# Full-height bias rows, one wait ahead of the decoder's scan, and a prologue with banks and code of its own

## The edit

The bias rows `bpart` become 128 rows high, with zeros below the three that hold the bias, and every bias product uses all 128. In the decoder the forget product and ScalarE's gates count up one semaphore, and the scan waits once for twice the step's number. The six embeddings of the prologue no longer go through the loop's helper but through `lead`, one on each engine: all six gathers are issued from the start into six row buffers (the loop uses the first two of them later), the transposes alternate between PSUM banks that the recurrence uses only later, ScalarE and VectorE take four transposed blocks in one instruction in place of two and three, the preparation of the bias rows and of the weights moves to earlier turns, and the loads of the decoder's weights wait for a gather to land.

```diff
-        bpart = sb("bpart", [PARTS, NB * P], BF16)
+        bpart = sb("bpart", [P, NB * P], BF16)
...
-        rows = sb("rows", [P, 2, GK])
+        rows = sb("rows", [P, LEAD, GK])
...
+        lead_t = (pA, z_f[0])
+        lead_t4 = (z_igo[0][0], z_igo[1][0])
+        lead_x = z_igo[1][1]
+        lead_row = (2, 3, 4, 5, 0, 1)
...
                     sp.dma_start(raw[q * D:(q + 1) * D, j, :], w).then_inc(s_lstm, 16)
+            sp.wait_ge(s_rows[lead_row[LEAD - 1]], 16)
...
-            pool.wait_ge(s_idx, 3)
-            for c, col in enumerate((0, NCH - 1)):
-                nc.gpsimd.indirect_dma_start(rows[:, c, :], None, table, bass.IndirectOffsetOnAxis(ap=idx[:, col:col + 1], axis=0)).then_inc(s_rows[c], 16)
             nc.gpsimd.memset(ident[:], 0.0).then_inc(s_const, 1)
             pool.wait_ge(s_const, 1)
             nc.gpsimd.affine_select(out=ident[:], in_=ident[:], compare_op=ALU.not_equal, fill=1.0, base=0,
                                     pattern=[[-1, P]], channel_multiplier=1).then_inc(s_const, 1)
-            nc.gpsimd.memset(halfneg[:], -0.5).then_inc(s_const, 1)
+            nc.gpsimd.memset(bpart[:], 0.0).then_inc(s_clear, 1)
             pool.wait_ge(s_const, 2)
             nc.gpsimd.tensor_copy(identb[:], ident[:]).then_inc(s_identb, 1)
+            def gather(k):
+                chunk = k // 2 if k % 2 == 0 else NCH - 1 - k // 2
+                nc.gpsimd.indirect_dma_start(rows[:, lead_row[k], :], None, table,
+                                             bass.IndirectOffsetOnAxis(ap=idx[:, chunk:chunk + 1], axis=0)).then_inc(s_rows[lead_row[k]], 16)
+            pool.wait_ge(s_idx, 3)
+            gather(0)
+            gather(1)
+            nc.gpsimd.memset(halfneg[:], -0.5).then_inc(s_const, 1)
+            gather(2)
+            gather(3)
             nc.gpsimd.tensor_copy(ident16[:], ident[:]).then_inc(s_const, 1)
             nc.gpsimd.memset(xT[:, 0:P], 0.0).then_inc(s_const, 1)
             nc.gpsimd.memset(xT[:, (NCH + 1) * P:], 0.0).then_inc(s_const, 1)
             nc.gpsimd.memset(ones[:], 1.0).then_inc(s_const, 1)
+            gather(4)
+            gather(5)
+            pool.wait_ge(s_const, 7)
             def wait_apart(count, n):
...
-                    nc.gpsimd.tensor_copy(idx_c[:, q:q + 1], idx[:, bass.ds(chunk, 1)]).then_inc(e_idx, 1)
-                    wait_apart(e_idx, j + LEAD + 1)
+                    nc.gpsimd.tensor_copy(idx_c[:, q:q + 1], idx[:, bass.ds(chunk, 1)]).then_inc(e_idx, 3 * SEED if isinstance(j, int) and j == -2 else SEED)
+                    wait_apart(e_idx, SEED * (j + 5))
                     pool.wait_ge(e_tr, SEED * (j + 7))
...
-                        act.wait_ge(e_lo, c + SEED * 6 + SEED // 2)
+                        act.wait_ge(e_lo, c + SEED // 2)
                         nc.scalar.activation(rT_hi[:, q, 2 * P:4 * P], pA[:, 2 * P:4 * P], ACT.Copy, scale=SX).then_inc(e_hi, SEED // 2)
                 if n:
...
+            def lead_high(j):
+                act.wait_ge(e_xn32, SEED * (j + 5))
+                nc.scalar.activation(xn[:, 0:D], xn32[:], ACT.Copy).then_inc(e_xnhi, SEED)
+            def lead(j):
+                q = j % 2
+                act.wait_ge(e_t4, SEED * (j + 7))
+                if j > 1 - LEAD:
+                    act.wait_ge(e_conv, SEED * (j + 5))
+                nc.scalar.activation(rT_hi[0:D, q, 4 * P:5 * P], lead_t4[q][0:D, 0:P], ACT.Copy, scale=SX).then_inc(e_hi4, SEED)
+                act.wait_ge(e_tr, SEED * (j + 7))
+                nc.scalar.activation(rT_hi[:, q, 0:4 * P], lead_t[q][:], ACT.Copy, scale=SX).then_inc(e_hi, SEED)
+                if j == -LEAD:
+                    act.wait_ge(s_row, 1)
+                    act.wait_ge(s_clear, 1)
+                    for k in range(3):
+                        nc.scalar.activation(bpart[0:PARTS, k * 4 * P:(k + 1) * 4 * P], b_rows[k][0:PARTS, :], ACT.Copy).then_inc(s_bpart, 1)
+                if 1 - LEAD <= j <= 4 - LEAD:
+                    k = (UF, UB, WF, WB)[j + LEAD - 1]
+                    act.wait_ge(s_lstm, 16 * 6)
+                    nc.scalar.activation(hi[:, k, :], raw[:, k, :], ACT.Copy, scale=S / HS if k in (UF, UB) else S).then_inc(s_whi, 1)
+                if j >= -3:
+                    lead_high(j - 1)
+                if j >= -4:
+                    col = ((NCH - 3) * D - j // 2 * D) if q else j // 2 * D + 2 * D
+                    act.wait_ge(e_hx, SEED * (j + 5))
+                    nc.scalar.activation(h1[:].rearrange("p c d -> p (c d)")[:, col:col + D], hx[:], ACT.Copy).then_inc(e_h1, SEED)
+                if j >= -3:
+                    col = j // 2 * P + 3 * P if q else (NCH - 1) * P - j // 2 * P
+                    act.wait_ge(e_xnT, SEED * (j + 4))
+                    nc.scalar.activation(xT[:, col:col + P], lead_x[:, 0:P // 2].bitcast(F16), ACT.Copy).then_inc(e_xT, SEED)
             for j in range(-LEAD, 0):
-                for h in range(8):
-                    embed(h, j // 2 * STEPS, j % 2, True, j >= -4, j >= -3)
-                if j == -4:
-
-                    act.wait_ge(s_lstm, 16 * 6)
-                    act.wait_ge(s_row, 1)
-                    for k in range(3):
-                        nc.scalar.activation(bpart[:, k * 4 * P:(k + 1) * 4 * P], b_rows[k][0:PARTS, :], ACT.Copy).then_inc(s_bpart, 1)
-                    for k in (UF, UB, WF, WB):
-                        nc.scalar.activation(hi[:, k, :], raw[:, k, :], ACT.Copy, scale=S / HS if k in (UF, UB) else S).then_inc(s_whi, 1)
+                lead(j)
+            lead_high(-1)
             gates(0, 0)
             with act.Fori(0, T // 2 - 4 * STEPS, STEPS) as i:
...
-                        act_step(0, s, dzi, dzf, daf, dai, dao, i * STEPS + s + 1)
+                        act_step(0, s, dzi, dzf, daf, dready, dao, i * STEPS + s + 1)
                     if first and s == 7:
...
-            mm(z, bpart[:, (4 * d + r) * H:(4 * d + r + 1) * H], ones[0:PARTS, 0:SEED * B], start=r in (0, 3))
+            mm(z, bpart[:, (4 * d + r) * H:(4 * d + r + 1) * H], ones[:, 0:SEED * B], start=r in (0, 3))
             mm(z, hi[:, WF + d, cols], x)
...
+            def products(q, last_, dst):
+                for m, k in PRODUCTS:
+                    rows_k = D if m == NK - 1 else P
+                    last = mm(dst, (rT_hi[:, q, :], rT_hi[:, q, :], rT_lo[:, q, :])[k][0:rows_k, m * P:(m + 1) * P],
+                              (cw_hi, cw_lo, cw_hi)[k][0:rows_k, m, :], start=(m, k) == (0, 0))
+                last.then_inc(last_, SEED)
+            def lead(j):
+                q = j % 2
+                buf = lead_row[j + LEAD]
+                pe.wait_ge(s_rows[buf], 16)
+                if j >= 2 - LEAD:
+                    pe.wait_ge(e_split, SEED * (j + 5))
+                nc.tensor.transpose(lead_t4[q][0:D, 0:P], rows[:, buf, (NK - 1) * P:GK], ident[:]).then_inc(e_t4, SEED)
+                for m in range(NK - 1):
+                    tr = nc.tensor.transpose(lead_t[q][:, m * P:(m + 1) * P], rows[:, buf, m * P:(m + 1) * P], ident[:])
+                tr.then_inc(e_tr, SEED)
+                if j >= 1 - LEAD:
+                    pe.wait_ge(e_split, SEED * (j + 6))
+                    if j >= -4:
+                        pe.wait_ge(e_hx, SEED * (j + 5))
+                    products(1 - q, e_conv, pB[:, 2 * P:2 * P + D])
+                if j >= -3:
+                    pe.wait_ge(e_xn, SEED * (j + 4))
+                    if j > -3:
+                        pe.wait_ge(e_xT, SEED * (j + 3))
+                    nc.tensor.transpose(lead_x[:, 0:P // 2].bitcast(F16), xn[:], ident16[:]).then_inc(e_xnT, SEED)
...
             pe.wait_ge(s_const, 2)
             for j in range(-LEAD, 0):
-                if j == -4:
+                if j == 1 - LEAD:
                     pe.wait_ge(s_col, 5)
                     pe.wait_ge(s_identb, 1)
                     for k in range(NB):
                         row = nc.tensor.matmul(b_rows[k // 4][0:PARTS, k % 4 * P:(k % 4 + 1) * P], bcol3[:, k, :], identb[:],
                                                start=True, stop=True, skip_group_check=True)
                     row.then_inc(s_row, 1)
-                if j == -5:
                     pe.wait_ge(s_cw, 4)
                 if j == -3:
                     pe.wait_ge(s_const, 4)
-                for h in range(8):
-                    embed(h, j // 2, j % 2, True, j >= -5, j >= -3)
+                    pe.wait_ge(s_bpart, 3)
...
             pe.wait_ge(s_prep, PREP)
-            pe.wait_ge(s_bpart, 3)
             pe.wait_ge(s_const, 7)
+            pe.wait_ge(e_split, SEED * LEAD)
+            pe.wait_ge(e_xT, SEED * 2)
             for d in range(2):
                 for g in range(4 if d == 0 else 3):
                     seed_input(d, g, 0, P if d == 0 else NCH * P + SEED * B)
+            pe.wait_ge(e_xT, SEED * 3)
             with pe.Fori(0, NCH // 2 - 4) as i:
                 pair(i, True, (True, True), (True, True))
...
```

(72 more changed lines are left out.)

## The computation

```python
x = clip(ids[16, 512] + (-4..4)); h = einsum('btkh,ohk->bto', emb[x], W) + b        # D = 64
xn = layernorm(h)
# two LSTMs of width 128, one forward and one backward, over the 512 positions
#   z = xn_t @ W + h @ U + b;  i,f,o = sigmoid; g = tanh;  c = f*c + i*g;  h = o*tanh(c)
latent = concat(last h of forward, last h of backward)
dec = LSTM(latent repeated 512 times)            # a third LSTM, 512 steps, all its h kept
h = h + dec @ Wo + bo
h = h + moe(layernorm(h))     # router 64-32-6, top 2 of 6 experts, each 64-64-64-64 with biases b1, b2, b3
```

## The kernel as it stood

| | us |
|---|---|
| median of 3 runs (lowest, highest) | 1910.31 (1910.23, 1910.49) |
| the profiled execution, its time | 1909.55 |
| its span in the trace | 1907.6 |
| busy: TensorE, VectorE, ScalarE, GpSimd | 1740.3, 1413.7, 1106.9, 255.0 |
| start of the first seed's bias product (end of the prologue) | 35.1 |
| start of the encoder's last bias product | 993.8 |
| ring without embedding, from 701.47: scan, tanh 701.72, hidden 701.97, second hidden 702.06, forget 702.15, low 702.26, next scan | 702.36 |
| decoder: forget product starts, lasts; scan starts | 1500.83, 0.17; 1501.06 |
| decoder: second hidden product starts, lasts; its low part starts | 1499.95, 0.17; 1500.16 |

### Its profile

How to read it: one execution, slowest core, us unless ns; L and a number is a source line. 1 busy time by engine, 2 the same in 40 slices (tenths; PEclk the granted TensorE clock), 3 DMA queues, 4 the chain that set the end, 5 groups by cost and what they waited for, 6 DMA issues and landing times.

```text
span 1907.6 us, 78486 instructions
## 1 busy us (share of the span) xinstructions
PE 1740.3 (91%) x25213; PEld 1403.5 (74%) x25213; DVE 1413.7 (74%) x9964; ACT 1106.9 (58%) x8726; POOL 255.0 (13%) x340
## 2 busy tenths in 40 slices
PE   5999999999999999999997888888888888888887
PEld 4888888888877777777775666666666666666665
DVE  5888888888876666666666777777777777777776
ACT  4777777777766655665554444444444444444443
POOL 3222222222000000000001111111111111111111
DMA  3111111111000000000000000000000000000000
GB/s 107 38 37 37 37 37 37 37 37 37 9 2 0 0 0 0 0 0 0 0 1 2 3 2 2 3 2 3 2 3 2 2 3 2 3 2 2 3 2 4
DMA packets 17738, 23.82 MB, mean 12 GB/s; under 512 B 12709, under 2 KB 12710, under 8 KB 17702
## 3 DMA queue, kind: packets, MB, share of 16 engines
q0 software_dynamic: 5120, 18.88, 3.5%
q1 hardware_dynamic: 12582, 4.50, 1.0%
HBM read 21.27 MB, written 2.10 MB: 12 GB/s over the span
## 4 chain that ended last, share of the span: by engine, by line
PE 34%; issue 28%; DVE 22%; ACT 8%; POOL 7%; DMA 0%; POOLq 0%; DVEq 0%; ACTq 0%
PE z_igo_b L502 10%; PE z_igo_f L502 9%; POOL ex L347 6%; ACT tcf L371 4%; DVE hhif L852 4%; PE pA L573 3%; DVE csb L847 3%; DVE csf L847 3%; ACT tcb L371 3%; PE z_f_f L502 3%; PE pB L502 3%; DVE h32b L854 2%; PE z_f_b L502 2%; DVE gfcf L841 2%; POOL rstd L345 2%
## 5 line engine op out<-in xcount | busy, mean ns | idle before, releaser
L502 PEld LDWEIGHTS z_igo_f<-hhif,hi 128*128 128x128 f16 x3072 | 242.8, 108 | 171.6 <-DVE hhif L852 135.3
L363 ACT ACTIVATE gff<-z_f_f 128x16 f32<-128x16 f32 x1024 | 187.2, 183 | 310.3 <-PE z_f_f L502 300.5
L502 PE MATMUL z_igo_f<-hhif,hi 128*128 128x16 f16 x3072 | 315.2, 183 | 50.2 <-DVE hhif L852 40.1
L502 PE MATMUL z_igo_f<-hhif,lo 128*128 128x16 f16 x3072 | 287.9, 174 | 0.0
L852 DVE SCALAR_TENSOR_TENSOR hhif<-gof,tcf 128x16 f16<-128x16 f32 x1024 | 178.5, 174 | 125.7 <-ACT tcf L371 98.1
L502 PEld LDWEIGHTS z_igo_f<-hhif,lo 128*128 128x128 f16 x3072 | 237.5, 111 | 9.4
L502 PE MATMUL z_igo_f<-hlof,hi 128*128 128x16 f16 x3072 | 233.5, 174 | 0.0
L841 DVE TENSOR_TENSOR gfcf<-gff,z_f_b 128x16 f32<-128x16 f32 x512 | 88.1, 172 | 160.2 <-ACT gff L363 153.6
L367 ACT ACTIVATE gof<-z_igo_f 128x16 f32<-128x16 f32 x1024 | 194.6, 190 | 0.0
L859 DVE TENSOR_TENSOR hlof<-h32f,hhif 128x16 f16<-128x16 f32 x1024 | 178.9, 175 | 17.4
L502 PE MATMUL z_f_f<-hlof,hi 128*128 128x16 f16 x1024 | 191.4, 187 | 0.0
(11 more groups left out here) (209 smaller groups left out, 6217.3 us busy)
## 6 DMA issues: line engine op xcount, KB each, us to landing
out_h<-yout SPq DMA_DIRECT2D x64, 32.0 KB
rows<-in_table,idx_c POOLq DMA_INDIRECT x62, 3.5
raw<-in_L_attn_Wd SPq DMA_DIRECT2D x2, 256.0 KB
raw<-in_L_attn_Uf SPq DMA_DIRECT2D x1, 256.0 KB, 2.9
raw<-in_L_attn_Ub SPq DMA_DIRECT2D x1, 256.0 KB, 4.1
raw<-in_L_attn_Wf SPq DMA_DIRECT2D x2, 128.0 KB, 5.1
raw<-in_L_attn_Wb SPq DMA_DIRECT2D x2, 128.0 KB, 5.4
raw<-in_L_attn_Ud SPq DMA_DIRECT2D x1, 256.0 KB
```

Source lines behind the costliest of these rows:

```text
L363: a.activation(gf[d][:], z_f[d][:, k * B:(k + 1) * B], ACT.Sigmoid, scale=1 / S).then_inc(af_, 1)
L502: return nc.tensor.matmul(o, l, r, start=start, stop=True, skip_group_check=True)
```

## Timing with the edit

Change in run time: -3.7%.

The kernel takes 1840.24 us (median of 4 runs, 1840.22 to 1840.46) against 1910.39 us before: ratio 0.9633, 95% interval 0.9616 to 0.965. The profiled execution took 1840.46 us, with a span of 1838.6 us, 69.0 us shorter than that of before.

The account below looks back on a forecast made before the run. Bounds: TensorE in the encoder with embedding, the VectorE-ScalarE ring without, one serial chain in the decoder. Savings of 37 (encoder) + 23 (decoder bias products) + 8 (single wait) + 7 (prologue) = 75 us give 1835 us, range 1806 to 1868.

Parts of the forecast that it names:

- drains of TensorE: Encoder seeds: each change of product height drains TensorE, about 0.08 + 0.11 = 0.19 us per seed, removed by full-height rows.
- at least 0.09 us: Encoder seed: the three-row bias product starts at least this long after the recurrent products ahead should have been fed.
- The strongest case against: Gap belongs to bfloat16, seeds save nothing; gathers cost 4 us, doubled count 0.01 us x 512; 1919 us; slower: 0.02.
- Encoder with embedding: Encoder while chunks are embedded: bound by TensorE, 1.99 us a step falls to 1.83, saving 0.16 x 235 = 37 us.
- the ring of VectorE and ScalarE: Encoder loop of scan, tanh, hidden, forget, scan: 0.885 us a half step, binding at 1.77 us a step without embedding.
- Encoder without embedding: Encoder steps without embedding, 1.77 us each: bound by VectorE and ScalarE, so TensorE's saving is idle there.
- Decoder, bias products: Two bias products per decoder chunk: 0.33 and 0.17 us idle weight loading; 0.37 x 63 = 23 us saved.
- Decoder, single wait: Decoder scan after its forget product: one wait starts it 0.04 us after, not 0.06; 0.015 x 512 = 8 us.
- Prologue: Six opening turns, 35 us: alternate banks, whole-row copies and early gathers make it 28 us, saving 7 us.

## Review

### Why the prediction was right, and which step of it failed

**What made the kernel faster.** The main cause is the height of the bias products: put alone into the kernel before, full-height rows took it from 1909.9 to 1846.9 us, 63 of the 70 us; with three rows put back alone, the changed kernel took 1894.4 us in place of 1840.2. In each of the encoder's 1024 seeds and twice per chunk of the decoder a product of three rows stood between products of 128. (A seed is the bias product and the two input products that open a gate's sums.) The three-row product started 0.16 us after the start of a group of three recurrent products where it now starts after 0.08 us, and the product behind it 0.16 us later where it is now 0.03 us: the two changes of height cost 0.08 + 0.13 = 0.21 us a seed. The forecast read 0.08 + 0.11 = 0.19 us a seed off the starts of neighbouring products, as drains of TensorE, and that held but for the 0.02 us. (Its "at least 0.09 us" for the first of the two doesn't fit its own sum; 0.08 is right.)

**Height or data type.** The strongest case against was that the gap belonged to the bfloat16 product. It did not: the product is bfloat16 in every kernel, and the gap goes with the rows. The traces hold a second case of it, in float16. The last three of each embedding's 15 products have 64 rows. In the changed kernel the first of them starts 0.18 us after a product of 128 rows, where products of one height stand 0.05 us apart:

```profile
267.78 0.24 PE L547 MATMUL pB<-cw_lo,rT_hi 128*128 128x64 f16 x1
267.83 0.24 PE L547 MATMUL pB<-cw_hi,rT_lo 128*128 128x64 f16 x1
268.01 0.23 PE L547 MATMUL pB<-cw_hi,rT_hi 64*128 64x64 f16 x1
268.06 0.24 PE L547 MATMUL pB<-cw_lo,rT_hi 64*128 64x64 f16 x1
```

These switches are in the kernel before as well, and the change leaves them. What the forecast called height is narrower: products of 96 rows gave 1838.6 us and no gap, of 64 rows 1899.4 us and both gaps. (Both are single runs.)
**Encoder with embedding.** Forecast: TensorE is the bound at 1.99 us a step; the saving shows until the ring of VectorE and ScalarE (scan, tanh, hidden, forget: 1.77 us) binds; embedding copies hold it at 1.83 us; 37 us in all (0.16 us x 235 steps, which is rather 38). Measured: 1.82 us a step and 36.7 us over the encoder. The chain of 200 to 400 us was TensorE alone before and is the ring of VectorE and ScalarE after.

The reason given for the last 0.05 us a step held only in part. They aren't spread over the copies. Of the 16 half steps of eight steps 13 take 0.89 to 0.90 us in the changed kernel, two take 0.94, and one takes 1.11, as it did before the change (means of the scans' distances over 25 chunks). That one is the half step in which the encoder's loop turns:

```profile
320.12 0.23 DVE L954 TENSOR_TENSOR_SCAN csf<-gif,gfcf 128x32 f32<-128x32 f32 x1
...
320.38 0.22 DVE L873 SCALAR_TENSOR_TENSOR hx<-pB,convb 128x64 f32<-128x64 f32 x1
320.85 0.18 DVE L959 SCALAR_TENSOR_TENSOR hhif<-gof,tcf 128x16 f16<-128x16 f32 x1 [0.25 <-ACT tcf L390]
...
321.23 0.22 DVE L954 TENSOR_TENSOR_SCAN csb<-gib,gfcb 128x32 f32<-128x32 f32 x1
```

The hidden product starts 0.73 us after the scan, where it is 0.50 us elsewhere; between the scan and the hidden product the trace has the loop's branch and register arithmetic of VectorE's sequencer, and VectorE is idle for 0.25 us. The 0.22 us that the half step is longer are most of the 0.35 us per eight steps above the ring. The stage without embedding turns its loop as often and has no such half step (0.89 us in all), so I take it that both are needed, the loop's turn and the embedding's work on VectorE; no run moved that work. The forecast's 1.83 us came out close partly by luck.

**Encoder without embedding.** Forecast: TensorE's saving is idle. So it was: half steps of 0.89 us (from scan to scan) before and after, while TensorE's busy share fell from 100% to 84%.

**Decoder, bias products.** Forecast: of 0.50 us of idle weight loading per chunk 0.37 us reach the end, 23 us. In the kernel before with full height alone the second step of a chunk went from 2.067 to 1.685 us: 0.382 us x the 62 chunks that have both products = 23.7 us. Right.

**Decoder, single wait: this step failed.** Forecast: the scan starts 0.015 us earlier in 512 steps, 8 us. Locally that was so, and a little more: from the end of the forget product to the scan it went from 54 to 34 ns. Beside three rows it gave 6.3 us. Beside full-height rows it gave nothing: with two waits put back alone the kernel took 1838.3 us, and the change has 1840.2 us, with overlapping intervals of their ratios (0.9613 to 0.964 and 0.9616 to 0.965). Seven steps of a chunk win 0.07 us together and the second loses 0.084 us: there VectorE's `y = proj + h` starts 0.11 us later, 1.18 us in place of 1.07 after the chunk's first scan, and the forget product and the scan follow late. TensorE's projection, which `y` reads, is no rival cause: its last product starts some 0.24 us before that scan in both. With three rows `y` is as late (1.19 us), but this is hidden, since TensorE holds that step at 2.067 us either way; take the drain away and VectorE's sequencer is the next bound. The forecast named a cost of the doubled count only in its case against. What its sum missed is that the single wait for 2n swaps a wait instruction for register arithmetic, and that two savings aimed at one step aren't a sum. The lists of instructions show the swap (in the whole program VectorE has 488 `ALU_OP` more and 512 waits fewer), and chunk 2, the same work ahead of the loop without register arithmetic, shows that the delay is not there without it: `y` starts 0.96 us after the scan with one wait and with two, and the single wait makes the step shorter, 1.67 us against 1.69. Which of the loop's register instructions delays `y` stays open; in the loop a single wait without the doubled count wasn't tried.

**Prologue.** Forecast 7 us; alone it gave 9.1 us (1901.1 us against 1910.2). Direction right, size a little low: six turns in 17.3 us from the first transpose (8.7) to the first seed (26.0), where it was 27.1 us (8.0 to 35.1). Which of its parts (banks, whole-row copies, early gathers) gave how much wasn't taken apart.

**The sum.** 37 + 23 + 8 + 7 = 75 us was forecast, 70.2 us came: the wait's 8 us were missing, and the prologue gave 2 us more than forecast. 1840.24 us lies 5 us above the 1835 us named.

### What to carry to other kernels

Look at the starts of neighbouring matmuls, not at their durations: a product of few rows between full ones has much the same duration (229 ns with three rows, 214 with 128) and yet cost 0.2 us around it; zeros below the rows, written once, take that away, and 96 rows were as good as 128. What it is worth is read stage by stage, from what binds when TensorE no longer does: here 0.38 us per chunk in the decoder's second step, some 0.16 of 0.42 us in an encoder step with embedding, and nothing without. A wait saved on VectorE can come back as register arithmetic in a loop, so undo small parts one by one when they share a step with a large one.

### What the runs showed of the hardware

The page of before gives TensorE a granted clock of 1.00 throughout, that of the change 0.50 from about 20 us on, and this explains none of the change. Nine more executions of the kernel before show 0.505 in three and 1.00 in six, and all lie between 1909.6 and 1910.3 us. The kernel before with full-height rows alone shows 1.00 and the changed kernel with two waits put back 0.50, and their encoder half steps without embedding are 0.889 and 0.888 us. The starts tell the clock: at 300 us products of 64 columns stood 0.05 us apart in the kernel before as well as after, which is 64 columns at 1.2 GHz (53 ns). In the changed kernel only the prologue had a stretch at 2.4 GHz; in the profiled execution of the kernel before, products of 64 columns stood 0.05 us apart there too (13.4 to 13.8 us). The granted clock after, by stretch (the third column from the end), and the products on both sides of the rise:

```profile
0.00:12.80 12.80, 4.14 (x32) 3.56 (x33) 3.94 (x22) 3.85 (x8) 10.16 (x24) 1.00 0.68 197
12.80:21.10 8.30, 4.09 (x58) 3.04 (x56) 6.11 (x22) 6.16 (x19) 2.45 (x8) 0.91 0.55 177
21.10:26.00 4.90, 3.73 (x38) 2.71 (x38) 4.18 (x16) 1.86 (x8) 2.49 (x4) 0.50 0.24 47
```

```profile
12.67 0.24 PE L547 MATMUL pB<-cw_lo,rT_hi 128*128 128x64 f16 x1
12.72 0.24 PE L547 MATMUL pB<-cw_hi,rT_lo 128*128 128x64 f16 x1
...
14.59 0.19 PE L547 MATMUL pB<-cw_lo,rT_hi 128*128 128x64 f16 x1
14.62 0.19 PE L547 MATMUL pB<-cw_hi,rT_lo 128*128 128x64 f16 x1
...
21.09 0.23 PE L547 MATMUL pB<-cw_lo,rT_hi 128*128 128x64 f16 x1
21.14 0.24 PE L547 MATMUL pB<-cw_hi,rT_lo 128*128 128x64 f16 x1
```

Products stand 0.05 us apart at 12.7, 0.03 at 14.6 and 0.05 at 21.1 us. TensorE had worked nearly without a pause from 8.7 to 12.8 us before the rise; from 12.8 to 21.1 us, with the fall near the end, it was busy for 4.1 of 8.3 us. The stretch is short and TensorE mostly waits in it, so I expect that it saved little; no run shows how much.

The changed kernel with bias products 64 rows high was slower than with three rows. It saved 10.8 us against the kernel before (1910.24 - 1899.42), where three rows with the same prologue and wait saved 15.5 us. Why the switch to 64 rows costs some 5 us more over the kernel stays open; the half step with embedding is 0.995 us in place of 0.989. It was run once.
